# Spreading reciprocal row sums through TensorE: one fp32 value, or two fp16 parts

## The chip, the cores and the metric

The kernel runs on one core of one Trainium2 chip. The core has five engines that run side by side and meet at semaphores: TensorE (PE in the profile, with its weight loads listed as PEld), VectorE (DVE), ScalarE (ACT), GpSimd (POOL) and SyncE (SP), which here only issues transfers. The metric is the time of one execution in microseconds of device time, and less is better. Before the change three runs gave 1891.0, 1888.66 and 1890.4 us, so the median is 1890.4 us.

## The reference, cut to what matters

The program is a chain of eight layers (four pairs of an attention and a feed-forward layer) on x of shape (4, 512, 256). The change is in the seventh, which is this:

```python
# x, context: (4, 512, 256); mask: (4, 512, 512); 16 heads of 64, one shared key/value head
xn = layer_norm(x, ln_g, ln_b);  cn = layer_norm(context, cln_g, cln_b)
q = (xn @ Wq).reshape(b, n, 16, 64).transpose(0, 2, 1, 3) * 64 ** -0.5
k, v = jnp.split(cn @ Wkv, 2, axis=-1)
sim = jnp.einsum('bhid,bjd->bhij', q, k) + mask[:, None, :, :]
attn = jax.nn.softmax(sim, axis=-1)               # e = exp(sim - max), divided by its row sum
out = jnp.einsum('bhij,bjd->bhid', attn, v).transpose(0, 2, 1, 3).reshape(b, n, 1024) @ Wout
val, gate = jnp.split(xn @ W1, 2, axis=-1)
x = x + out + (jax.nn.silu(gate) * val) @ W2      # x here is the layer's own input
```

The kernel doesn't divide the 512 x 512 probabilities. It multiplies the undivided exponentials by v and scales the small product (64 values for each token and head) by the reciprocal of the row sum.

## The kernel before, in words

The seventh stage is `parallel_attention_stage` (its tiles are named l3x_...). It treats the four batches one after the other. A batch has 16 heads and 4 tiles of 128 tokens, so 64 units (UNITS), and four units that share a pair of heads (2 heads, 2 token tiles) make a group; there are 16 groups in a batch (GROUPS) and 64 in the stage. Each engine runs its own list of instructions, written out by loops over a counter u with fixed lags, and nothing is scheduled by a planner. The order on the engines is that of the loops:

- PE, for each u: at even u `scores(b, u)` (L3329 and L3332: scores of two units into PSUM banks u % 3, so they wait until VectorE has taken what stood there two units before); at every fourth u, for the group eight units back, `weigh` (L3358: probabilities times v, in fp32, 8 matmuls of 256 columns) and then `spread_inv` (L3371); then `turn_prob` of unit u - 3 (L3342: four 128x128 fp32 transposes of the probabilities).
- VectorE, for each u: in some batches one piece of the next batch's LayerNorm (`following`, below); the unit's scores plus mask with the row's minimum, into `biased` and `neg_max` (L3554); at u % 4 == 2 `invert` (L3529: the reciprocal of a group's four row sums, 128x4); at every fourth u the copy of one transposed probability tile out of PSUM (L3565, it waits for `turn_prob`); and at every fourth u `scale` (L3536), which multiplies the weighed values by the spread reciprocals.
- ScalarE, for each u: the exponential with its row sum (L3458), the copy of three in four transposed tiles (L3467), and `keep` (L3446), which copies the spread reciprocals out of PSUM into `inv_cols`, since `scale` reads its other operand from PSUM.
- GpSimd: `parts` splits each scaled group into two fp16 parts (L3226, L3228), and `split.chunk` prepares the weights of the last stage.

The row sums lie with tokens on the partitions, but the weighed values have tokens along the free dimension and the 64 head values on the partitions. `spread_inv` bridges the two. It uses the reciprocal of a unit (one column, 128 tokens), repeated 64 times, as the stationary operand, and the 128x128 identity as the moving one, so that 64 partitions each receive the 128 reciprocals in a row. With two heads (`i`, which selects the left or right 64 columns of the array by tile_position) and two token tiles (`j`) that is four matmuls for a group. Both operands are fp32, and each fp32 matmul of this kind appears in the trace as two records: 64 groups have 512 records of L3371.

The LayerNorm of the next batch is cut into six pieces on VectorE, which stand at u = 11, 15, 19, 23, 27 and 31 of batches 0 to 2 (the last batch has none). In this order they are: statistics of x, statistics of the context, normalising x, statistics of the normalised x again, normalising the context, and normalising x again. A statistics piece is L117, L121 and L124, a normalising piece L130 and L133. Each stands after an `invert` and before the next L3554. The piece at u = 4k + 3 falls into the stretch from one `invert` to the next, and this text calls that stretch the group of that piece. In a group VectorE's instructions are, from `invert` on: the piece, L3554 for u % 4 == 3, `scale`, L3554 for u % 4 == 0, the copy L3565, L3554 for u % 4 == 1, and L3554 for u % 4 == 2.

## Time and profile before

| What | Value |
|---|---|
| median of three runs | 1890.4 us |
| the profiled execution, its own time | 1891.6 us |
| its span in the trace | 1889.8 us |
| TensorE's mean granted clock in it | 0.909 |
| PE / DVE / ACT / POOL busy share of the span | 84% / 55% / 45% / 28% |
| stretch of the seventh stage's attention loops (first to last L3371) | 930.9 to 1500.7 us |
| L3371 in the stage | 512 matmul records, 38.8 us busy |

The profiled execution took 1.8 us more than its span, which lies around it, and it was 1.2 us over the median. Busy shares are averages over eight stages with different limits, so they say little about this change. What counts is which engine waits for which inside one group of the seventh stage. A row of the timeline gives the start in us, the duration in us, the engine and line, the operation, the tiles (out<-in), shapes with types, and how many instructions are merged in it; a bracket at the end gives the engine's idle time before it and what ended that. Durations of matmuls overlap (a row's duration ends when the last result is out), so the cost of a block on PE is read from its start to the start of the next block.

### The profile page before, as it was taken

The numbers are of one execution on the slowest core, as the hardware profiler recorded it, in microseconds if no ns is written. First come the engines' busy times: TensorE is split into PE (matmuls) and PEld (weight loads), VectorE is DVE, ScalarE is ACT, GpSimd is POOL, SyncE is SP. The second block draws the span as 40 slices with busy tenths as digits, with TensorE's granted clock in tenths as the row PEclk, the third lists the DMA queues.
The fourth block names the chain that finished last, engine by engine and source line by source line (L and its number), as shares of the span: only waits on it lengthen the run. The fifth ranks groups of instructions, "written<-read, shape, count | busy, mean of one in ns | idle before, by whom it ended". The sixth has DMA issues, their size and how long they took to land. (4 is left out here: it accounts for less than half of the span.)

```text
span 1889.8 us, 30403 instructions
## 1 busy us (share of the span) xinstructions
PE 1583.3 (84%) x10566; PEld 1053.1 (56%) x10566; DVE 1037.6 (55%) x2711; ACT 846.0 (45%) x1756; POOL 529.7 (28%) x570
## 2 busy tenths in 40 slices
PE   5999787873657768984999999999999954999994
PEld 2233366652335546762457556656746634888883
DVE  6543375457685463346784585377366455444443
ACT  2667424122731111323774577277367512555551
POOL 2000120001231043534074047008405405333321
PEclk8999887787878888995999999999999976999997
DMA  3000220021024024765033013004202214677775
GB/s 128 1 1 1 62 76 12 1 90 46 1 103 147 25 75 141 249 214 185 1 119 105 1 61 141 24 1 143 94 1 84 72 49 154 230 233 233 233 226 167
DMA packets 90831, 185.62 MB, mean 98 GB/s; under 512 B 10672, under 2 KB 56368, under 8 KB 90360
## 3 DMA queue, kind: packets, MB, share of 16 engines
q1 hardware_dynamic: 73176, 125.59, 20.4%
q0 software_dynamic: 17536, 58.51, 9.0%
q8 instruction: 67, 1.10, 0.2%
q14 instruction: 52, 0.43, 0.1%
HBM read 145.74 MB, written 44.40 MB: 101 GB/s over the span
## 5 line engine op out<-in xcount | busy, mean ns | idle before, releaser
L3458 ACT ACTIVATE l3x_prob<-l3x_biased,l3x_neg_max 128x512 f32<-128x512 f32 x256 | 183.8, 721 | 39.4 <-DVE l3x_neg_max L3554 36.0
L3554 DVE CUSTOM_DVE_ANT_0 l3x_biased<-ps,l3x_mask 128x512 f32<-128x512 f32 x256 | 173.4, 681 | 14.2 <-PE ps L3332 7.4
L2913 PE MATMUL ps<-l3f_x_hi,l3f_w 128*128 128x256 f16 x1012 | 171.1, 274 | 3.8 <-DVE l3f_x_lo L3040 2.4
L402 ACT ACTIVATE l0x_prob<-ps 128x1024 f32<-128x1024 f32 x128 | 122.5, 1028 | 80.2 <-PE ps L347 80.2
L3342 PE MATMUL ps<-ident,l3x_prob 128*128 128x128 f32 x1024 | 143.6, 284 | 1.4 <-ACT l3x_prob L3458 1.4
L2913 PE MATMUL ps<-l3f_x_lo,l3f_w 128*128 128x256 f16 x506 | 138.7, 274 | 0.0
L3467 ACT ACTIVATE l3x_probT<-ps 128x512 f32<-128x512 f32 x192 | 112.2, 586 | 43.2 <-PE ps L3342 43.1
L3358 PE MATMUL ps<-l3x_probT,l3x_v 128*64 128x256 f32 x1024 | 124.6, 385 | 5.0 <-ACT l3x_probT L3467 5.0
L3342 PEld LDWEIGHTS ps<-ident,l3x_prob 128*128 128x128 f32 x1024 | 112.7, 143 | 28.2 <-issue 22.2
L3029 DVE TENSOR_TENSOR l3f_h<-l3f_silu,ps 128x256 f32<-128x256 f32 x115 | 48.3, 421 | 140.5 <-ACT l3f_silu L2978 140.4
L2913 PEld LDWEIGHTS ps<-l3f_x_hi,l3f_w 128*128 128x128 f16 x1012 | 99.4, 98 | 18.7 <-issue 4.4
L2871 POOL DMA_INDIRECT y_rows<-l3f_y,l3f_y_no x46 | 45.4, 988 | 181.6 <-ACT l3f_y L2987 174.6
L2927 PE MATMUL ps<-l3f_w,l3f_h_hi 128*128 128x256 f16 x552 | 96.2, 274 | 0.0
L3358 PEld LDWEIGHTS ps<-l3x_probT,l3x_v 128*64 128x64 f32 x1024 | 67.8, 136 | 47.3 <-issue 12.0
L3565 DVE COPY l3x_probT<-ps 128x512 f32<-128x512 f32 x64 | 44.2, 690 | 89.7 <-PE ps L3342 88.9
L3329 PE MATMUL ps<-l3x_k_hi,l3x_q 128*128 128x512 f16 x256 | 78.2, 388 | 13.1 <-DVE l3x_neg_max L3554 13.1
L2978 ACT ACTIVATE l3f_silu<-ps 128x256 f32<-128x256 f32 x138 | 52.6, 382 | 81.7 <-PE ps L2913 79.9
L3255 PE MATMUL ps<-l3x_x_hi,l3x_w 128*128 128x512 f16 x256 | 81.6, 380 | 0.0
L3098 POOL TENSOR_TENSOR l3x_raw_parts<-l3x_raw,l3x_raw_parts 128x1088 f16<-128x1088 f32 x32 | 72.1, 2254 | 2.7
L367 PE MATMUL ps<-l0x_prob,l0x_v 128*32 128x512 f32 x512 | 68.0, 604 | 3.0 <-DVE l0x_oT L456 2.5
L3432 ACT ACTIVATE l3x_q<-ps 64x512 f16<-64x512 f32 x64 | 37.8, 591 | 61.0 <-PE ps L3255 60.6
L3226 POOL CAST l3x_o_hi<-l3x_o 128x256 f16<-128x256 f32 x64 | 27.9, 436 | 131.8 <-DVE l3x_o L3536 131.8
(623 smaller groups left out, 3589.4 us busy)
## 6 DMA issues: line engine op xcount, KB each, us to landing
l3f_w<-l3f_parts SPq DMA_DIRECT2D x23, 1408.0 KB, 6.6
l3f_w<-l3f_parts SPq DMA_DIRECT2D x23, 768.0 KB, 6.4
l3x_raw<-in_l3f_weights POOLq DMA_DIRECT2D x32, 544.0 KB, 3.9
l3f_parts<-l3x_raw_parts POOLq DMA_DIRECT2D x32, 544.0 KB, 3.2
l2f_w<-in_l2f_w SPq DMA_DIRECT2D x46, 256.0 KB, 3.2
xs_rows<-in_blank_rows SPq DMA_DIRECT2D x1, 5934.0 KB, 25.1
l2f_xs<-xs_rows SPq DMA_DIRECT2D x23, 258.0 KB, 3.2
l2f_y_in<-y_rows SPq DMA_DIRECT2D x8, 512.0 KB, 7.8
```

Source lines behind the costliest of these rows:

```text
L367: last = nc.tensor.matmul(ps[r:r + 32, AV_BANK, :], values[:, b % 2, j, 4 * g + head, :, :], probs[:, head, :], start=(j == 0 and at == 0) ...
L402: nc.scalar.activation(prob[:, n % KEPT, 2 * h:2 * h + 2, :], ps[:, bank:bank + 2, :], ACT.Sigmoid, scale=0.25).then_inc(prob_ready, 1)
L2913: last = nc.tensor.matmul(ps[:, f % RING, g * N:(g + 1) * N], w13[:, i, part, c * 2 * F + at:c * 2 * F + at + P], x[:, i, c, :], start=(n ...
L2927: last = nc.tensor.matmul(ps[:, 4 + i, j * D:(j + 1) * D], hT[0:m, i, f, j * P:(j + 1) * P], w2[0:m, i, part, f * D:(f + 1) * D], start=(n ...
L3098: G.tensor_tensor(lo, raw, hi, ALU.subtract).then_inc(self.lo_made, 1)
L3255: last = nc.tensor.matmul(out, a, b, start=(begin and n == 0), stop=(end and n == len(passes) - 1))
L3329: nc.tensor.matmul(ps[:, (u + i) % 3, :], q2[:, 2 * hp + i, tile], k_hi[:], start=True, stop=False)
L3342: last = nc.tensor.transpose(ps[:, turned_bank(unit), s * P:(s + 1) * P], prob[:, unit % 4, s * P:(s + 1) * P], core.ident[:])
L3358: last = nc.tensor.matmul(ps[rows, av_bank(group), 0:HALF].rearrange("p (j q) -> p j q", j=2), v[:, s, :], probT[:, group % 2, :, i, s * P ...
L3458: nc.scalar.activation(prob[:, unit % 4, :], biased[:, unit % 4, :], ACT.Exp, scale=-1.0, bias=neg_max[:, u // 4, u % 4:u % 4 + 1], accum_ ...
L3467: nc.scalar.activation(prob_slot(made), ps[:, turned_bank(made), :], ACT.Copy).then_inc(copied[0], 1)
L3554: V.tensor_tensor_reduce(out=biased[:, unit % 4, :], in0=ps[:, u % 3, :], in1=mask[:, u % 8 // 2, :], scale=-1.0, scalar=3.0e38, op0=ALU.a ...
```

## The change

`invert` on VectorE makes, after the reciprocal, its product with 4096 rounded to fp16 (the high part), and then the same product minus the high part, also as fp16 (the low part). Each of the two new instructions works on 128x4 and waits for the semaphore of the one before it. `spread_inv` on PE multiplies the two parts, one after the other into the same PSUM columns, with an fp16 copy of the identity, so a group has eight fp16 matmuls in place of four fp32 ones. `keep` on ScalarE is the same copy with a scale of 1/4096. GpSimd makes the fp16 identity once, at the start of the stage, and PE waits for it before the first group.

```diff
@@ stage set-up
+    LIFT = 4096.0
+        inv_parts = st.sb("inv_parts", [P, 2, GROUPS, 4], F16)
+        ident_half = st.sb("ident_half", [P, P], F16)
@@ gpsimd
             norms(0)
+            G.tensor_copy(ident_half[:], core.ident[:]).then_inc(ident_ready, 1)
@@ tensor, spread_inv
                 pe.wait_ge(inv_ready, group + 1)
+                if group == 0:
+                    pe.wait_ge(ident_ready, 1)
                 for j in range(2):
                     at = HALF + j * P
-                    for i in range(2):
-                        rows = slice(i * HD, (i + 1) * HD)
-                        unit = 2 * j + i
-                        last = nc.tensor.matmul(ps[rows, av_bank(group), at:at + P],
-                                                inv[:, group % GROUPS, unit:unit + 1].to_broadcast([P, HD]), core.ident[:],
-                                                start=True, stop=True, tile_position=(0, i * HD))
+                    for part in range(2):
+                        for i in range(2):
+                            rows = slice(i * HD, (i + 1) * HD)
+                            unit = 2 * j + i
+                            last = nc.tensor.matmul(ps[rows, av_bank(group), at:at + P],
+                                                    inv_parts[:, part, group % GROUPS, unit:unit + 1].to_broadcast([P, HD]),
+                                                    ident_half[:], start=(part == 0), stop=(part == 1),
+                                                    tile_position=(0, i * HD))
@@ scalar, keep
-                nc.scalar.activation(inv_cols[:, group % 2, :], ps[:, av_bank(group), HALF:S], ACT.Copy
-                                     ).then_inc(inv_kept, 1)
+                nc.scalar.activation(inv_cols[:, group % 2, :], ps[:, av_bank(group), HALF:S], ACT.Copy,
+                                     scale=1.0 / LIFT).then_inc(inv_kept, 1)
@@ vector, invert
                 dve.wait_ge(exp_done, 4 * group + 4)
-                V.reciprocal(inv[:, g, :], total[:, g, :]).then_inc(inv_ready, 1)
+                V.reciprocal(inv[:, g, :], total[:, g, :]).then_inc(inv_made, 1)
+                dve.wait_ge(inv_made, group + 1)
+                hi, lo = inv_parts[:, 0, g, :], inv_parts[:, 1, g, :]
+                V.tensor_scalar(hi, inv[:, g, :], LIFT, None, ALU.mult).then_inc(inv_hi, 1)
+                dve.wait_ge(inv_hi, group + 1)
+                V.scalar_tensor_tensor(out=lo, in0=inv[:, g, :], scalar=LIFT, in1=hi, op0=ALU.mult, op1=ALU.subtract
+                                       ).then_inc(inv_ready, 1)
```

PE's list inside one group, before the change (the program's matmuls; an fp32 one of L3358 or L3371 is two records in the trace):

```order
L3329 MATMUL ps<-l3x_k_hi,l3x_q 128x512 x2
L3332 MATMUL ps<-l3x_k_lo,l3x_q 128x512 x2
L3358 MATMUL ps<-l3x_probT,l3x_v 64x256 x8
L3371 MATMUL ps<-ident,l3x_inv 64x128 x4
L3342 MATMUL ps<-ident,l3x_prob 128x128 x8
```

and with the change:

```order
L3334 MATMUL ps<-l3x_k_hi,l3x_q 128x512 x2
L3337 MATMUL ps<-l3x_k_lo,l3x_q 128x512 x2
L3363 MATMUL ps<-l3x_probT,l3x_v 64x256 x8
L3379 MATMUL ps<-l3x_ident_half,l3x_inv_parts 64x128 x8
L3347 MATMUL ps<-ident,l3x_prob 128x128 x8
```

Only the spreading block differs, and it stays between the weighing and the transposes. VectorE's list in a group with a statistics piece of the next batch's LayerNorm (l3x_bn_ctx, l3x_mv_ctx and l3x_var_ctx hold the context's statistics), before the change:

```order
L3554 ISA l3x_neg_max 128x1
L3529 RECIPROCAL l3x_inv<-l3x_total 128x4
L117 BN_STATS l3x_bn_ctx<-l3x_ctx 128x6 x4
L121 BN_AGGR l3x_mv_ctx<-l3x_bn_ctx 128x2 x4
L124 TENSOR_SCALAR l3x_var_ctx<-l3x_mv_ctx 128x4
L3554 ISA l3x_biased,l3x_neg_max<-ps,l3x_mask 128x512
L3554 ISA l3x_neg_max 128x1
L3536 TENSOR_TENSOR l3x_o<-ps,l3x_inv_cols 128x256
```

and with the change:

```order
L3569 ISA l3x_neg_max 128x1
L3538 RECIPROCAL l3x_inv<-l3x_total 128x4
L3541 TENSOR_SCALAR l3x_inv_parts<-l3x_inv 128x4
L3543 SCALAR_TENSOR_TENSOR l3x_inv_parts<-l3x_inv,l3x_inv_parts 128x4
L117 BN_STATS l3x_bn_ctx<-l3x_ctx 128x6 x4
L121 BN_AGGR l3x_mv_ctx<-l3x_bn_ctx 128x2 x4
L124 TENSOR_SCALAR l3x_var_ctx<-l3x_mv_ctx 128x4
L3569 ISA l3x_biased,l3x_neg_max<-ps,l3x_mask 128x512
L3569 ISA l3x_neg_max 128x1
L3551 TENSOR_TENSOR l3x_o<-ps,l3x_inv_cols 128x256
```

The two new instructions stand between the reciprocal and whatever followed it: here the LayerNorm piece, in a group without a piece the next L3554.

## Rows read from the trace of the kernel before

**Rows 1.** The page's second part: TensorE's granted clock, 40 slices.

```profile
PEclk8999887787878888995999999999999976999997
```

**Rows 2.** The answer on line L3371: shortest/median/longest ns, first and last start.

```profile
L3371 PEld LDWEIGHTS ps<-ident,l3x_inv x512: 136/137/138, 930.7 to 1500.5; 128*64 128x64 f32 x171
L3371 PE MATMUL ps<-ident,l3x_inv x512: 272/273/273, 930.9 to 1500.7; 128*64 128x128 f32 x171
```

**Rows 3.** Timeline of PE, a group without a LayerNorm piece (batch 1).

```profile
1153.19 0.61 PE L3371 MATMUL ps<-ident,l3x_inv 128*64 128x128 f32 x8
...
1159.14 0.61 PE L3371 MATMUL ps<-ident,l3x_inv 128*64 128x128 f32 x8
1159.67 1.09 PE L3342 MATMUL ps<-ident,l3x_prob 128*128 128x128 f32 x8
...
1162.54 0.59 PE L3329 MATMUL ps<-l3x_k_hi,l3x_q 128*128 128x512 f16 x2
1163.06 0.39 PE L3332 MATMUL ps<-l3x_k_lo,l3x_q 64*128 64x512 f16 x2
1163.38 1.95 PE L3358 MATMUL ps<-l3x_probT,l3x_v 128*64 128x256 f32 x16
1165.16 0.61 PE L3371 MATMUL ps<-ident,l3x_inv 128*64 128x128 f32 x8
```

**Rows 4.** Timeline of DVE in the same group.

```profile
1162.31 0.17 DVE L3529 RECIPROCAL l3x_inv<-l3x_total 128x4 f32<-128x4 f32 x1
1162.40 0.66 DVE L3554 CUSTOM_DVE_ANT_0 l3x_biased<-ps,l3x_mask 128x512 f32<-128x512 f32 x1
...
1166.39 0.69 DVE L3565 COPY l3x_probT<-ps 128x512 f32<-128x512 f32 x1 [2.06 <-PE ps L3342]
```

**Rows 5.** Timeline of PE in the fourth stage, 16-bit transposes of 128 columns.

```profile
505.57 0.62 PE L1512 MATMUL ps<-l1f_ident,l1f_xq 128*128 128x128 bf16 x8 [0.55 <-DVE l1f_xq L1608]
506.02 0.38 PE L1522 MATMUL ps<-l1f_xqT,l1f_gateT 128*128 128x512 bf16 x1
```

**Rows 6.** Timeline of PEld: loads of 64 columns, 16-bit (one tile), fp32 (two tiles).

```profile
517.26 0.14 PEld L1522 LDWEIGHTS ps<-l1f_xqT,l1f_gateT 128*64 128x64 bf16 x2 [0.42 <-issue]
...
1163.38 0.14 PEld L3358 LDWEIGHTS ps<-l3x_probT,l3x_v 128*64 128x64 f32 x2 [0.23 <-issue]
```

**Rows 7.** Groups by line, PEld: mean ns of one 16-bit load of 64 columns.

```profile
L1522 PEld LDWEIGHTS ps<-l1f_xqT,l1f_upT 128*64 128x64 bf16 x8 | 0.9, 110 | 0.8
```

**Rows 8.** Timeline of DVE in batch 0, groups with LayerNorm pieces.

```profile
950.06 0.69 DVE L3565 COPY l3x_probT<-ps 128x512 f32<-128x512 f32 x1 [0.69 <-PE ps L3342]
...
951.38 0.69 DVE L3554 CUSTOM_DVE_ANT_0 l3x_biased<-ps,l3x_mask 128x512 f32<-128x512 f32 x1
...
953.56 0.38 DVE L121 BATCH_NORM_AGGREGATE l3x_mv_again<-l3x_bn_again 128x2 f32<-128x6 f32 x4
953.98 0.17 DVE L124 TENSOR_SCALAR l3x_var_again<-l3x_mv_again 128x4 f32<-128x4 f32 x1
954.32 0.69 DVE L3554 CUSTOM_DVE_ANT_0 l3x_biased<-ps,l3x_mask 128x512 f32<-128x512 f32 x1 [0.17 <-DVE l3x_var_again L124]
...
955.28 0.68 DVE L3554 CUSTOM_DVE_ANT_0 l3x_biased<-ps,l3x_mask 128x512 f32<-128x512 f32 x1
...
957.41 0.69 DVE L3554 CUSTOM_DVE_ANT_0 l3x_biased<-ps,l3x_mask 128x512 f32<-128x512 f32 x1
...
958.11 2.73 DVE L130 TENSOR_SCALAR l3x_ctx<-l3x_ctx,l3x_mv_ctx,l3x_rstd_ctx 128x256 f32<-128x256 f32 x4
...
962.03 0.68 DVE L3554 CUSTOM_DVE_ANT_0 l3x_biased<-ps,l3x_mask 128x512 f32<-128x512 f32 x1
...
963.87 0.69 DVE L3554 CUSTOM_DVE_ANT_0 l3x_biased<-ps,l3x_mask 128x512 f32<-128x512 f32 x1
...
971.09 0.69 DVE L3554 CUSTOM_DVE_ANT_0 l3x_biased<-ps,l3x_mask 128x512 f32<-128x512 f32 x1
```

**Rows 9.** Timeline of PE in batch 0, the group of the context's normalising.

```profile
962.77 0.60 PE L3329 MATMUL ps<-l3x_k_hi,l3x_q 128*128 128x512 f16 x2 [0.34 <-DVE l3x_neg_max L3554]
```

More of the change, by code:

```diff
@@ L3181, in parallel_attention_stage @@
         inv_ready, inv_spread, inv_kept, scaled = (st.sem(n) for n in ("inv_ready", "inv_spread", "inv_kept", "scaled"))
+        inv_made, inv_hi, ident_ready = st.sem("inv_made"), st.sem("inv_hi"), st.sem("ident_half_ready")
         copied = [st.sem("probT_by_act"), st.sem("probT_by_vector")]
```

## The prediction

> **What bounds the kernel now.** I read the page's slices first, then the answer on the line that changes, then one group of four units on each engine's timeline, and last the groups in which LayerNorm pieces stand. The clock row has 9 in all but two of the slices that hold the attention loops, from 931 to 1501 us [rows 1, 2], and one slice is 47 us. TensorE mostly runs at its upper level, 2.4 GHz, there, so durations can be taken as they stand.
>
> PE paces an ordinary group. The starts of the spreading block are 5.95 and then 6.02 us apart [rows 3], and that alternation repeats through the stage, so a group is 5.98 us on average. VectorE meanwhile waits 2.06 us for PE before its copy L3565 [rows 4]. Inside the group the spreading block takes 1159.67 - 1159.14 = 0.53 us [rows 3]; its exact value lies between that and 0.54. It is followed directly by the transposes, on which VectorE's copy and everything after it hang.
>
> One loop inside the group runs over both engines. PE's scores at 1162.54 could start only when VectorE's L3554 had taken an earlier unit, which it had when the reciprocal behind it started, at 1162.31 [rows 3, 4]. That loop begins at PE's preceding scores, behind the spreading block, so it keeps its length and moves with the block. A shorter block is therefore worth its full difference wherever VectorE is not late for another reason.
>
> In batches 0 to 2 it is. The last L3554 of a group starts at 951.38, 957.41, 963.87 and 971.09 us [rows 8]. The gaps are 6.03, 6.46 and 7.22 us, and in the last two PE waits for VectorE [rows 9]. These are the groups in which the context's normalising and the second normalising of x stand (L130, 2.73 us for the former [rows 8]).
>
> **PE's side of the change.** Four fp32 matmuls, eight records, become eight fp16 ones, so the count of records stays at 512 [rows 2]. The weighing shows how column-tiled fp32 runs: 16 records of 256 columns from 1163.38 to 1165.16, 1.78 us [rows 3], so 0.22 us for two records side by side, one in each half of the array. For 128 columns that is 0.11 us per pair. Four pairs give 0.44 us, and about 0.10 us is left of the 0.53 to 0.54: the step from the half-array tiles back to the whole array. The scores show the same price. From 1162.54 to 1163.06 two full matmuls of 512 columns take 0.52 us, against 0.43 us by the weighing's rate for 16-bit columns (the same 0.22 us per 512), and the row-tiled pair from 1163.06 to 1163.38 takes 0.32 us for one 0.22 us pass [rows 3].
>
> In 16 bits eight matmuls of 128 columns take 506.02 - 505.57 = 0.45 us, 0.056 us each [rows 5]. If the two halves of the array go on working side by side, the new block is 4 x 0.056 + 0.10 = 0.33 us, which is 0.21 us less than before. The bounds are no gain (0.54 us, if something other than columns sets the pair rate) and 0.32 us of gain (if the 0.10 us went too). I take 0.21 us: the columns, the tiles and the step at the end are all on rows.
>
> Whether the loads of the stationary operand keep up is the doubtful part. Two 64-column 16-bit loads to the same tile are together busy for 0.14 us [rows 6], and one of them lasts 0.11 us [rows 7], so the second starts 0.03 us after the first. Two fp32 loads of the weighing to different halves are together busy for 0.14 us as well [rows 6], and one 64-column fp32 load lasts 0.137 us [rows 2], so they run side by side. A load of 0.03 us, or even two in a row, fits into 0.056 us.
>
> The Trainium skill, page "TensorE: Matmul & The Clock Gate", section "LDWEIGHTS (loading the stationary operand)", says otherwise: a load takes its columns divided by 1.2 GHz, 53 ns for 64 columns. Two in a row would then be 107 ns per pair, just what a pair costs now, and by that rule PE would gain nothing. The second load's early start speaks against the rule for 16-bit loads, but no row shows 16-bit loads of both halves.
>
> **VectorE's side.** `invert` grows by a 128x4 TENSOR_SCALAR and a 128x4 SCALAR_TENSOR_TENSOR, each waiting for the one before. The trace has one such linked step: the last L121 ends at 953.56 + 0.38 = 953.94, and L124, which waits for it, starts at 953.98 [rows 8]. A 128x4 instruction lasts 0.17 us [rows 4, 8], so a link is 0.17 + 0.04 = 0.21 us and two are 0.42 us. The lower bound is a link that costs only what the reciprocal costs now, 1162.40 - 1162.31 = 0.09 us [rows 4], so 0.18 us. The upper is the step from L124 to the next L3554, 954.32 - 953.98 = 0.34 us [rows 8], so 0.68 us. I take 0.42 us, since its row has the same kind of wait on the instruction itself.
>
> Queued behind the new pair are the LayerNorm piece if there is one, the next L3554, `scale` and another L3554, and then the copy that waits for PE. In an ordinary group the 2.06 us before the copy cover the 0.42 us. The spreading itself doesn't wait either: the reciprocal stands at 1162.31 and the block at 1165.16 [rows 3, 4], so even with 0.42 us more some 2 us are left.
>
> In the groups with pieces the cover is thinner. There are six per batch in three batches:
> - Three with statistics. The L3554 at 955.28 lets the next scores start 0.74 us later (as 962.03 to 962.77 in the group where PE waits), and the group's last L3554 comes 1.10 us after that (962.77 to 963.87) [rows 8, 9]. That makes 957.12 against the 957.41 seen, 0.29 us of slack. VectorE's own loop is thus 6.03 - 0.29 = 5.74 us. With 0.42 us it is 6.16 us, longer than PE's new 5.77 us, so it sets the pace: 0.16 us more than the present 6.00 (two of 6.02 and one of 5.95) instead of 0.21 us less.
> - One with the first normalising of x. Its copy waits 0.69 us for PE [rows 8]; 0.42 us of new work and PE's 0.21 us fit in, so PE keeps its gain.
> - Two that VectorE already bounds (6.46 and 7.22 us). They grow by the full 0.42 us each.
>
> **The rest.** `keep` is the same instruction with another constant, 128x256, and is priced at nothing; the spread values wait for it in PSUM and ScalarE is idle for part of every group. GpSimd's fp16 identity is one cast before work that waits for ScalarE, and PE's single wait for it comes dozens of microseconds later: nothing, at worst the cast's own fraction of a microsecond once. If that cover were gone it would still be paid once and not 64 times. Behind the stage all engines wait for one another through data, so the last stage moves with it.
>
> **The sum.** Of 64 groups, 49 are PE's: 49 x -0.21 = -10.3 us. Nine statistics groups: 9 x 0.16 = +1.4 us. Six normalising groups that VectorE bounds: 6 x 0.42 = +2.5 us. Together -6.4 us. The profiled execution took 1891.6 us, so it would take 1885.2; it lies 1.2 us over the median of 1890.4 us, which becomes 1884.0 us.
>
> **Rivals.**
> 1. The pair rate doesn't fall. Loads or the issue of eight separate matmuls keep a pair at 0.11 us. For it: no row has 16-bit matmuls in both halves. Against it: the early start of the second load in rows 6. Then PE's 49 groups gain nothing, the nine become 6.16 instead of 6.00 and the six grow by 0.42: +3.9 us, 1894.3 us, slower. It decides from where 49 times the gain is under 3.9 us, a gain below 0.08 us per group, a pair slower than 0.09 us. This also covers the case that the change doesn't do what it says.
> 2. The links are dear, 0.34 us each. For it: the same engine's step in rows 8. Against it: that step goes through a wait of its own and an empty instruction ahead of L3554. The nine grow by 5.74 + 0.68 - 6.00 = 0.42 us, the six by 0.68 us: -10.3 + 3.8 + 4.1 = -2.4 us, 1888.0 us, hardly a difference. Equality with the time before would need 0.84 us for the pair of links.
> 3. The links are cheap, 0.09 us each: the nine then shrink by 0.08 us and the six grow by 0.18, so -10.3 - 0.7 + 1.1 = -9.9 us, 1880.5 us. For it: the reciprocal's 0.09 us. Against it: the new instructions need their predecessor's result, and the one step in rows 8 that does costs more. The Trainium skill, page "VectorE: DVE Perf Modes", section "The DRAIN you can't avoid", says that a semaphore after each instruction costs nothing extra, which would be this case. The 0.04 us between the end of L121 and L124 is against it.
>
> **Chances.** The forecast 0.68 (its own range 1882 to 1887), rival 1 0.10, rival 2 0.12, rival 3 0.10. About 0.2%, 3.8 us, is what a measurement of this kernel can tell from no change. The forecast and rival 3 lie beyond it but for a small edge; rival 2 straddles it. So faster 0.77, same 0.13, slower 0.10. The range of 1880 to 1890 us takes in rivals 2 and 3. It leaves out rival 1 and the block's upper bound (0.32 us in 49 groups with the same losses, 1890.4 - 15.7 + 3.9 = 1878.6 us), to which I give 0.03 out of the forecast's share.
>
> **What would show it.** Right: the spreading block, start to next start, at 0.33 us in all 64 groups; ordinary groups at about 5.77 us; the start of the reciprocal to the next instruction behind the new pair at about 0.51 us instead of 0.09; the three VectorE gaps above at about 6.16, 6.88 and 7.64 us, with PE waiting for neg_max in the statistics groups too. Wrong: a block near 0.54 us (rival 1), links of 0.34 or 0.09 us (rivals 2, 3), PE waiting for the reciprocals, a lower granted clock in the loops, or ordinary groups that don't shorten with the block, which would mean that the loop between scores and L3554 is not behind the block as I read it.

## The result, and the profile after

The changed kernel takes 1883.7 us (median of eight runs, 1882.5 to 1884.8) against 1891.7 us before (eight runs, 1888.7 to 1894.7). The ratio is 0.9957, with a 95% interval from 0.9946 to 0.9968, or 8 us less, between 6 and 10. The forecast was 1884.0 us, from a median before of 1890.4 us (three runs).

The page of the changed kernel has these lines that answer to those before:

```profile
span 1882.2 us, 30533 instructions
PE 1567.8 (83%) x10566; PEld 1039.4 (55%) x10566; DVE 1082.3 (58%) x2839; ACT 847.6 (45%) x1756; POOL 530.1 (28%) x571
PEclk8999987787879888995999999999999977999997
```

PE's count of records is unchanged and PE is busy for less time. VectorE has 128 instructions more and is busy for 45 us more, which is far more than 128 small instructions of 0.17 us (22 us): that is the first sign of what the prediction missed. The clock row differs from [rows 1] in single slices only, and over the attention loops of each of the four batches TensorE's granted clock is 1.00 in both kernels, so the clock has no part in the difference there.

The answer on the changed line, as in [rows 2], now with the waits behind it:

```profile
L3379 PEld LDWEIGHTS ps<-l3x_ident_half,l3x_inv_parts x512: 105/110/110, 929.9 to 1493.3; 128*64 128x64 f16 x171
L3379 PE MATMUL ps<-l3x_ident_half,l3x_inv_parts x512: 219/219/219, 930.1 to 1493.3; 128*64 128x128 f16 x171
  DVE l3x_inv_parts L3543: 0.7, 3
```

PE's weight loads waited 0.7 us in all for the new parts, three times, each time for the last group of a batch. Timeline of PE, the group that answers to [rows 3]:

```profile
1156.53 0.39 PE L3379 MATMUL ps<-l3x_ident_half,l3x_inv_parts 128*64 128x128 f16 x8
1156.85 1.09 PE L3347 MATMUL ps<-ident,l3x_prob 128*128 128x128 f32 x8
...
1162.34 0.39 PE L3379 MATMUL ps<-l3x_ident_half,l3x_inv_parts 128*64 128x128 f16 x8
...
1168.07 0.39 PE L3379 MATMUL ps<-l3x_ident_half,l3x_inv_parts 128*64 128x128 f16 x8
```

The block, start to next start, takes 0.32 us (it was 0.53), and the groups 5.81 and 5.73 us (6.02 and 5.95). Timeline of VectorE in that group, then in batch 0 around the context's normalising, the stretch of [rows 8]:

```profile
1159.48 0.17 DVE L3538 RECIPROCAL l3x_inv<-l3x_total 128x4 f32<-128x4 f32 x1
1159.69 0.17 DVE L3541 TENSOR_SCALAR l3x_inv_parts<-l3x_inv 128x4 f16<-128x4 f32 x1
1159.90 0.16 DVE L3543 SCALAR_TENSOR_TENSOR l3x_inv_parts<-l3x_inv,l3x_inv_parts 128x4 f16<-128x4 f32 x1
1160.04 0.69 DVE L3569 CUSTOM_DVE_ANT_0 l3x_biased<-ps,l3x_mask 128x512 f32<-128x512 f32 x1
...
957.52 0.17 DVE L3538 RECIPROCAL l3x_inv<-l3x_total 128x4 f32<-128x4 f32 x1
957.73 1.32 DVE L3541 TENSOR_SCALAR l3x_inv_parts<-l3x_inv 128x4 f16<-128x4 f32 x1
959.08 0.16 DVE L3543 SCALAR_TENSOR_TENSOR l3x_inv_parts<-l3x_inv,l3x_inv_parts 128x4 f16<-128x4 f32 x1
959.16 2.20 DVE L130 TENSOR_SCALAR l3x_ctx<-l3x_ctx,l3x_mv_ctx,l3x_rstd_ctx 128x256 f32<-128x256 f32 x4
```

And GpSimd at that time:

```profile
956.77 2.25 POOL L3098 TENSOR_TENSOR l3x_raw_parts<-l3x_raw,l3x_raw_parts 128x1088 f16<-128x1088 f32 x1
...
959.96 0.50 POOL L3230 CAST l3x_o_hi<-l3x_o 128x256 f16<-128x256 f32 x1
960.54 0.67 POOL L3232 TENSOR_TENSOR l3x_o_lo<-l3x_o,l3x_o_hi 128x256 f16<-128x256 f32 x1
```

Two links at 0.21 us each are seen in the first group (1159.48, 1159.69, 1159.90). In the second the same TENSOR_SCALAR of 128x4 lasts 1.32 us, up to 959.05, and GpSimd's TENSOR_TENSOR ends at 956.77 + 2.25 = 959.02. VectorE's instruction takes 0.17 us by itself, so it looks as if it had been held until GpSimd was done; e4 below tests that.

The table gives the time from one spreading block to the next, in us, from PE's timeline of each profiled execution. "Statistics" is the third such group of batch 0, "sum" the total of the 60 intervals that lie inside the four batches.

| kernel | ordinary | statistics | context | second of x | sum |
|---|---|---|---|---|---|
| before | 5.95, 6.02 | 5.95 | 6.54 | 7.14 | 357.7 |
| after | 5.74, 5.81 | 6.09 | 7.57 | 7.21 | 353.2 |
| e1 links only | 5.95, 6.03 | 6.09 | 7.58 | 7.22 | 362.8 |
| e2 fp16, no links | 5.74, 5.81 | 5.73 | 6.76 | 7.15 | 346.9 |
| e3 one part | 5.62, 5.70 | 5.67 | 6.84 | 7.15 | 341.7 |
| e4 small GpSimd work | 5.74, 5.81 | 6.09 | 6.49 | 5.73 | 345.5 |
| e5 interleaved | 5.83, 7.10 | 9.35 | 5.83 | 7.12 | 380.8 |
| e6 reciprocal twice | 5.74, 5.81 | 5.95 | 6.84 | 7.15 | 349.5 |
| e7 pieces spread | 5.74, 5.81 | 5.74 | 6.43 | 6.45 | 355.1 |
| e8 the same, before | 5.95, 6.02 | 5.95 | 6.17 | 5.95 | 353.1 |
| e9 early GpSimd | 5.74, 5.81 | 5.74 | 7.96 | 5.73 | 364.8 |
| e10 the same, before | 5.95, 6.02 | 5.95 | 6.88 | 5.95 | 364.9 |
| e11 e5 with e4 | 5.75, 5.83 | 5.77 | 6.73 | 5.75 | 343.9 |
| e12 GpSimd in pieces | 5.74, 5.81 | 6.10 | 7.22 | 7.14 | 351.9 |

(In e7 and e8 LayerNorm's pieces stand elsewhere, so the columns are places in the batch there and not kinds of work. The table leaves out the first statistics group of each batch: 6.02, 6.38 and 6.03 us before and 6.48, 6.24 and 6.24 us in the changed kernel.)

### The profile page after: what moved, and what is told of

Its sections match the earlier page's. It is cut to its first block and busy times, and to the rows that moved or that the text cites. A ratio compares the mean times of both kernels' runs of the same rounds, so it can differ in the third digit from the quotient of the medians.

```text
span 1882.2 us, 30533 instructions
## 1 busy us (share of the span) xinstructions
PE 1567.8 (83%) x10566; PEld 1039.4 (55%) x10566; DVE 1082.3 (58%) x2839; ACT 847.6 (45%) x1756; POOL 530.1 (28%) x571
## 5 line engine op out<-in xcount | busy, mean ns | idle before, releaser
L3569 DVE CUSTOM_DVE_ANT_0 l3x_biased<-ps,l3x_mask 128x512 f32<-128x512 f32 x256 | 174.4, 686 | 11.6 <-PE ps L3337 5.2
L3098 POOL TENSOR_TENSOR l3x_raw_parts<-l3x_raw,l3x_raw_parts 128x1088 f16<-128x1088 f32 x32 | 72.3, 2258 | 2.7
L2927 PEld LDWEIGHTS ps<-l3f_w,l3f_h_hi 128*128 128x128 f16 x552 | 53.7, 97 | 17.8 <-issue 9.7
```

Source lines behind the costliest of these rows:

```text
L2927: last = nc.tensor.matmul(ps[:, 4 + i, j * D:(j + 1) * D], hT[0:m, i, f, j * P:(j + 1) * P], w2[0:m, i, part, f * D:(f + 1) * D], start=(n ...
L3098: G.tensor_tensor(lo, raw, hi, ALU.subtract).then_inc(self.lo_made, 1)
L3569: V.tensor_tensor_reduce(out=biased[:, unit % 4, :], in0=ps[:, u % 3, :], in1=mask[:, u % 8 // 2, :], scale=-1.0, scalar=3.0e38, op0=ALU.a ...
```

## The experiments

The theory after the two traces: the change is the sum of a saving on TensorE (0.21 us in every group that TensorE paces) and a loss on VectorE (two links, and in some groups a hold by GpSimd). The rivals: the saving comes from elsewhere, for instance the clock at the start of batches; the links are free; the long TENSOR_SCALAR has a cause of its own.

**e1, the links alone.** VectorE's side of the change with the fp32 spreading of before:

```diff
-                    for part in range(2):
-                        ... inv_parts[:, part, ...], ident_half[:], start=(part == 0), stop=(part == 1)
+                        ... inv[:, ...], core.ident[:], start=True, stop=True   # as before
```

> Before, with VectorE's two added instructions behind the reciprocal (and TensorE behind the last of them) but with the fp32 spreading of before. Theory: the added instructions cost only where VectorE paces the loop: about +0.11 us in each of 9 groups of 4 units that hold LayerNorm statistics, and about +1.1 us per batch in the pair of groups that normalise (context and second of x), three times; nothing in the other groups, whose TensorE pace stays 5.95 to 6.02 us. Sum about +4.3 us, ratio 1.0023. The uneven split inside the pair (about +1.0 and +0.1) tells a wait on GpSimd's work in the first TENSOR_SCALAR from two plain links of 0.21 us each, which would give +0.42 in each of the six groups and +4.0 in all. Rival: the links are hidden everywhere, ratio 1.000, and what the normalising groups lost in the changed kernel has another cause.

Measured: ratio 1.0019 (1.0010 to 1.0027), +3.6 us. The timeline of VectorE:

```profile
960.30 1.32 DVE L3535 TENSOR_SCALAR l3x_inv_parts<-l3x_inv 128x4 f16<-128x4 f32 x1
961.65 0.16 DVE L3537 SCALAR_TENSOR_TENSOR l3x_inv_parts<-l3x_inv,l3x_inv_parts 128x4 f16<-128x4 f32 x1
961.74 2.20 DVE L130 TENSOR_SCALAR l3x_ctx<-l3x_ctx,l3x_mv_ctx,l3x_rstd_ctx 128x256 f32<-128x256 f32 x4
```

The links cost what was expected, and their loss is uneven inside the pair (+1.04 and +0.08 in the table against before), as in the changed kernel. It doesn't hang on TensorE's part of the change.

**e2, the fp16 spreading alone.** The reciprocal goes straight into the first part:

```diff
-                V.reciprocal(inv[:, g, :], total[:, g, :]).then_inc(inv_made, 1)
-                ... V.tensor_scalar(hi, ...); V.scalar_tensor_tensor(out=lo, ...)
+                V.reciprocal(inv_parts[:, 0, g, :], total[:, g, :]).then_inc(inv_ready, 1)
```

> The changed kernel with the reciprocal written straight into the first fp16 part, unlifted, and the second part set to zero once; the two linked instructions are gone (left out: the rounding remainder of the reciprocal). TensorE does the same eight fp16 matmuls. Theory: the TensorE saving alone, 0.21 us in each of the 58 groups that TensorE paces, and 0 in the six normalising groups that VectorE paces: -12.2 us, ratio 0.9935; the statistics groups fall to 5.74 to 5.81 us. Rival: the gain of the changed kernel comes mostly from elsewhere (clock windows at the start of batches, an earlier start of the loop); then the links' removal gives little and the ratio stays at about 0.996.

Measured: ratio 0.9930 (0.9915 to 0.9944), -13 us. All ordinary groups are 0.21 us shorter and the statistics groups follow TensorE (all but one, of 6.17 us in batch 1). So the spreading is worth -13 us. The links cost +3.6 us with the old spreading (e1) and some 5 us with the new one (the step from this kernel to the changed one), where PE's shorter groups hide less of them; the rival that puts the gain elsewhere falls. One thing came out otherwise: the context group grew from 6.54 to 6.76 us though VectorE has no instruction more. VectorE's timeline there:

```profile
959.91 0.17 DVE L3539 RECIPROCAL l3x_inv_parts<-l3x_total 128x4 f16<-128x4 f32 x1
960.00 2.95 DVE L130 TENSOR_SCALAR l3x_ctx<-l3x_ctx,l3x_mv_ctx,l3x_rstd_ctx 128x256 f32<-128x256 f32 x4
```

The four TENSOR_SCALARs, 2.73 us before [rows 8], take 2.95 us. VectorE now arrives earlier at the same GpSimd instruction: of the four, the first lasts 1.50 us where it was 1.28, and the others are unchanged. The RECIPROCAL in front of them, under the same GpSimd instruction, is not.

**e3, half the matmuls.** As e2, with four matmuls instead of eight:

```diff
-                    for part in range(2):
+                    for part in range(1):
```

> As the run without links, but the second part is not multiplied at all: four fp16 matmuls in the spreading block in place of eight. Theory: the block is two pairs at 0.056 us and 0.10 us of change between tile shapes, 0.21 us, so 0.11 us less than with eight: ordinary groups 5.63 to 5.70 us, and -18 us against before, ratio 0.990. Rival: the 0.32 us of the block is mostly a fixed cost of the change of shapes and not 0.056 per pair; then groups stay at 5.74 to 5.81 and the ratio at 0.9935.

Measured: ratio 0.9906 (0.9892 to 0.9920), -18 us. PE's timeline:

```profile
1160.09 0.28 PE L3379 MATMUL ps<-l3x_ident_half,l3x_inv_parts 128*64 128x128 f16 x4
1160.30 1.09 PE L3347 MATMUL ps<-ident,l3x_prob 128*128 128x128 f32 x8
```

The block is 0.21 us with two pairs and 0.32 us with four. So a pair costs 0.055 us and what is left is 0.10 us, the two terms of the prediction. That the 0.10 us is the step back to the whole array, as the prediction has it, no run isolates. This is the fastest kernel here that keeps the work of all stages. It leaves out the rounding remainder of the reciprocals, which is then of fp16 precision, so it is faster by a weaker computation, and not the same one.

**e4, GpSimd's long instructions cut short.**

```diff
-        G.tensor_copy(hi, raw).then_inc(self.hi_made, 1)
+        G.tensor_copy(hi[:, 0:8], raw[:, 0:8]).then_inc(self.hi_made, 1)
...
-        G.tensor_tensor(lo, raw, hi, ALU.subtract).then_inc(self.lo_made, 1)
+        G.tensor_tensor(lo[:, 0:8], raw[:, 0:8], hi[:, 0:8], ALU.subtract).then_inc(self.lo_made, 1)
```

> The changed kernel, with GpSimd's CAST and TENSOR_TENSOR on the weight chunks cut from 1088 columns to 8 (left out: nearly all of the split of the next stage's weights). Theory: VectorE's 128x4 TENSOR_SCALAR waits for a GpSimd instruction under way on the same memory; with these short it lasts 0.17 us in nearly all of the 64 groups (sum about 11 to 13 us, before 30.8), the normalising TENSOR_SCALARs fall to 1.38 us for four, and the two normalising groups fall from 7.57 and 7.21 us to TensorE's pace of 5.8: about -3.2 us per batch, -9.7 us against the changed kernel, ratio to before about 0.9905. Rival: the long TENSOR_SCALAR has another cause (its own access pattern, issue on VectorE); then it keeps lasting 1.1 to 1.3 us in the normalising groups and the ratio stays at 0.9957.

Measured: ratio 0.9926 (0.9914 to 0.9939), -14 us, where -18 was expected. The groups of VectorE in the answer by line, of this kernel and (second fence) of the changed one, from 930 to 1590 us; columns are busy us and mean ns of one:

```profile
L3544 DVE TENSOR_SCALAR l3x_inv_parts<-l3x_inv 128x4 f16<-128x4 f32 x64 | 12.2, 190 | 2.2
L3546 DVE SCALAR_TENSOR_TENSOR l3x_inv_parts<-l3x_inv,l3x_inv_parts 128x4 f16<-128x4 f32 x64 | 10.8, 169 | 2.2
```

```profile
L3541 DVE TENSOR_SCALAR l3x_inv_parts<-l3x_inv 128x4 f16<-128x4 f32 x63 | 30.6, 486 | 2.2
L3543 DVE SCALAR_TENSOR_TENSOR l3x_inv_parts<-l3x_inv,l3x_inv_parts 128x4 f16<-128x4 f32 x63 | 20.4, 324 | 2.2
```

From 486 and 324 ns to 190 and 169: the cause is GpSimd. The second group of x falls by 1.48 us to TensorE's pace. The context's stays at 6.49, because GpSimd's splitting of the scaled groups, which this kernel keeps, is still there: a TENSOR_SCALAR of 0.57 us at 961.26 ends at 961.83, 0.02 us after GpSimd's L3233 of 0.67 us that began at 961.14. The statistics groups stay at 6.09 us, so what they lost is the links' and not GpSimd's.

**e5, the three small instructions set apart.**

```diff
+                    if u % 4 == 0 and 0 <= u // 4 - 1 < GROUPS:   # behind the copy
+                        invert(b, u // 4 - 1)
...
+                    if u % 4 == 1 and 0 <= u // 4 - 1 < GROUPS:
+                        high_part(b, u // 4 - 1)
                     if u % 4 == 2 and 0 <= u // 4 - 1 < GROUPS:
-                        invert(b, u // 4 - 1)
+                        low_part(b, u // 4 - 1)
```

> The changed kernel, with the three small VectorE instructions set two and more steps of the unit loop apart (reciprocal one step and a half earlier, behind the copy; the TENSOR_SCALAR a step later; the SCALAR_TENSOR_TENSOR where it was), so that each finds its operand long finished. Theory: a link costs 0.21 us only because the next instruction waits for the end of the one before; apart, the two cost about 0.06 to 0.09 us each. The statistics groups fall from 6.09 to about 5.85 us (-2 us in 9 groups), the two normalising groups by 0.25 to 1.0 us each, since the TENSOR_SCALAR no longer meets GpSimd's instruction just ahead of LayerNorm's own; -3 to -5 us against the changed kernel, ratio to before about 0.9935 to 0.994. Rival: the price of a small instruction is its issue, not the wait between them; then the groups stay at 6.09, 7.57 and 7.21 and the ratio at 0.9957.

Measured: ratio 1.0112 (1.0097 to 1.0128), +21 us, and by the two ratios some 29 us slower than the changed kernel. Both expectations were wrong. VectorE, GpSimd and PE in the last batch:

```profile
1455.99 1.51 DVE L3541 TENSOR_SCALAR l3x_inv_parts<-l3x_inv 128x4 f16<-128x4 f32 x1
1457.42 0.68 DVE L3571 CUSTOM_DVE_ANT_0 l3x_biased<-ps,l3x_mask 128x512 f32<-128x512 f32 x1
...
1455.23 2.25 POOL L3098 TENSOR_TENSOR l3x_raw_parts<-l3x_raw,l3x_raw_parts 128x1088 f16<-128x1088 f32 x1
...
1458.17 0.60 PE L3334 MATMUL ps<-l3x_k_hi,l3x_q 128*128 128x512 f16 x2 [1.27 <-DVE l3x_neg_max L3571]
```

The TENSOR_SCALAR is held until GpSimd is done (1457.48) and now has L3571 right behind it, which PE needs at once: PE waits 1.27 us, and of the last batch's groups every second one is of this kind. In the changed kernel such holds in ordinary groups stand ahead of the copy, where VectorE has 1.7 us to spare. The links themselves did become cheap: the second statistics group of each batch, which meets no hold, takes 5.77 us and not 6.09.

The 9.35 us in the table holds one thing more. PE and the granted clock (third number from the end of the second fence, which is the stretch from 963 to 964 us; 1.00 is 2.4 GHz and 0.50 is 1.2 GHz) in the third statistics group of batch 0:

```profile
961.53 0.61 PE L3334 MATMUL ps<-l3x_k_hi,l3x_q 128*128 128x512 f16 x2 [1.89 <-DVE l3x_neg_max L3571]
...
962.40 3.57 PE L3363 MATMUL ps<-l3x_probT,l3x_v 128*64 128x256 f32 x16
```

```profile
963.00:964.00 1.00, 1.00 (x8) 0.59 (x6) 0.83 (x4) 0.00 (x0) 0.92 (x3) 0.50 0.80 318
```

PE had idled for 1.89 us behind the held VectorE, and then, from 963 to 965 us, its clock was at the lower level: the weighing took 3.57 us and not 1.95. In batch 1 PE waited 1.90 us at this place and the clock stayed at 1.00; the interval and the next are 7.72 and 7.38 us there, 9.35 and 5.83 in batch 0, the same sum to 0.1 us. So the fall of the clock moved the loss and added next to nothing to it.

**e6, a second reciprocal in place of the TENSOR_SCALAR.**

```diff
+                V.reciprocal(inv_parts[:, 0, g, :], total[:, g, :])
                 V.reciprocal(inv[:, g, :], total[:, g, :]).then_inc(inv_made, 1)
-                V.tensor_scalar(hi, inv[:, g, :], LIFT, None, ALU.mult).then_inc(inv_hi, 1)
```

> The changed kernel, with the TENSOR_SCALAR replaced by a second RECIPROCAL that writes the first fp16 part straight from the row sums (left out: the lift by 4096); one link fewer. Theory: RECIPROCAL does not wait for GpSimd (0.16 to 0.17 us in all 64 in the changed kernel), so the 1.1 to 1.3 us waits go or move to the SCALAR_TENSOR_TENSOR or to LayerNorm's TENSOR_SCALAR; statistics groups about 5.97 us (-0.12 each), context group about 7.1 us, second of x still about 7.2 us; -2 to -3 us against the changed kernel, ratio about 0.9945. Rival: any small VectorE instruction on SBUF operands waits for GpSimd; then the second RECIPROCAL lasts up to 1.3 us and the context group stays at 7.5 us.

Measured: ratio 0.9946 (0.9932 to 0.9960), -10 us; the interval overlaps that of the changed kernel, so only the trace tells them apart. VectorE in the group of the second normalising of x:

```profile
966.87 0.17 DVE L3538 RECIPROCAL l3x_inv_parts<-l3x_total 128x4 f16<-128x4 f32 x1
966.96 0.15 DVE L3539 RECIPROCAL l3x_inv<-l3x_total 128x4 f32<-128x4 f32 x1
967.14 1.76 DVE L3542 SCALAR_TENSOR_TENSOR l3x_inv_parts<-l3x_inv,l3x_inv_parts 128x4 f16<-128x4 f32 x1
```

Under a running L3098 (966.62 to 968.88) both reciprocals take their usual time, and the SCALAR_TENSOR_TENSOR takes over the hold. The steps show the link, too: 0.09 us between the two that don't wait for each other, 0.18 us to the one that does. The statistics groups are 5.95 us, 0.14 less than with two links.

**e7 and e8, LayerNorm cut into 14 pieces**, with the new and with the old spreading:

```diff
-                attention(b, norms(b + 1) if b + 1 < B else [])
+                attention(b, spread_norms(b + 1) if b + 1 < B else [])   # 14 pieces, u = 11, 15, ... 63
...
-                    norms(b + 1)                          # GpSimd: norm1, normc, norm2
+                    norm1.pool(pool, b + 1)
+                    normc.pool(pool, b + 1)
                 for c in range(split.PER):
+                    if c == 3 and b + 1 < B: norm2.pool(pool, b + 1)
                     split.chunk(pool, b * split.PER + c)
```

> The changed kernel, with the LayerNorm work of the next batch cut into 14 pieces of at most 1.7 us over the loop instead of 6 of up to 3 us. Theory: VectorE then paces no group (or only where GpSimd holds it), all 64 groups run at TensorE's 5.74 to 5.81 us, and the change is worth its full 0.21 us in each: about -13 us against the same arrangement with the old spreading, and about -18 us against before, ratio 0.990 to 0.991. Rival: VectorE's waits for GpSimd and links come back wherever a piece stands, 0.3 us in each of 14 groups; then ratio 0.993.

> The kernel before (fp32 spreading, no links) with the LayerNorm work cut into the same 14 pieces. Theory: only the excess of the six normalising groups goes, (0.55 + 1.2) us three times: -5 us, ratio 0.9972, and the difference to the same arrangement with the changed spreading is -13 us. Rival: cutting the LayerNorm costs as much as it saves (links of its own), ratio 1.000.

Measured: e7 ratio 0.9974 (0.9965 to 0.9983), e8 0.9970 (0.9959 to 0.9981). e8 came as expected; for e7 both theory and rival were too hopeful, and in this arrangement the change is worth nothing. The three statistics groups have gone to TensorE's pace, but from the sixth interval of a batch on e7's are 6.43, 6.45, 6.68, 7.11 and 7.33 us. VectorE in one of them, with GpSimd's L3098 from 979.05 to 981.32:

```profile
977.82 1.18 DVE L3582 TENSOR_SCALAR l3x_inv_parts<-l3x_inv 128x4 f16<-128x4 f32 x1
979.03 0.16 DVE L3584 SCALAR_TENSOR_TENSOR l3x_inv_parts<-l3x_inv,l3x_inv_parts 128x4 f16<-128x4 f32 x1
979.12 2.36 DVE L3520 TENSOR_SCALAR l3x_ctx<-l3x_ctx,l3x_mv_ctx,l3x_rstd_ctx 128x256 f32<-128x256 f32 x1
```

One group has two holds, one behind GpSimd's CAST and one, for a single TENSOR_SCALAR of a quarter of the context, behind the TENSOR_TENSOR. With the old spreading there is only the second, and the slack before the copy mostly covers it. So the new small instructions cost more than their links: each is one more chance to be held.

**e9 and e10, GpSimd's weight chunks begun earlier**, new and old spreading:

```diff
-                if b + 1 < B:
-                    norms(b + 1)
                 for c in range(split.PER):
                     split.chunk(pool, b * split.PER + c)
+                    if b + 1 < B and c == 0: norm1.pool(pool, b + 1); normc.pool(pool, b + 1)
+                    if b + 1 < B and c == 1: norm2.pool(pool, b + 1)
```

> The changed kernel, all its work kept, with GpSimd's three LayerNorm instructions of the next batch moved behind the first and second weight chunk of a batch instead of ahead of all chunks. Before, GpSimd waits for the third LayerNorm's statistics and then works off the chunks and output parts that piled up, back to back, just where VectorE normalises. Theory: with the chunks begun early GpSimd has no backlog in the two normalising groups, the held TENSOR_SCALARs (1.1 to 1.3 us there) fall to 0.17 us and the LayerNorm's own to about 0.41 us each, and the two groups go from 7.57 and 7.21 to about 6.1 us: -2.6 us per batch, -7.7 us against the changed kernel, ratio to before about 0.992. Rival: GpSimd's work only moves, and holds VectorE in other groups that have no room (as in the interleaved run); then the ratio is 0.9957 or above.

> The kernel before with the same reordering of GpSimd's LayerNorm instructions. Theory: only LayerNorm's TENSOR_SCALARs were held there, so the normalising groups fall from 6.54 and 7.14 to TensorE's 5.95 to 6.02 us: -5 us, ratio 0.9973. The difference to the same order with the changed spreading is then what the change is worth where GpSimd does not interfere: -0.21 us in 58 groups less some +0.1 us in 15, about -10 us. Rival: no backlog mechanism, ratio 1.000.

Measured: ratios 1.0029 (1.0019 to 1.0039) and 1.0030 (1.0021 to 1.0040), both slower than before. For e9 the rival was right; for e10 neither was, as its rival had no change. Between the two the change is worth nothing, where -10 us was expected. VectorE and GpSimd in e9:

```profile
948.20 1.19 DVE L3544 TENSOR_SCALAR l3x_inv_parts<-l3x_inv 128x4 f16<-128x4 f32 x1
949.42 0.16 DVE L3546 SCALAR_TENSOR_TENSOR l3x_inv_parts<-l3x_inv,l3x_inv_parts 128x4 f16<-128x4 f32 x1
949.50 3.33 DVE L130 TENSOR_SCALAR l3x_xn<-x_sb,l3x_mv,l3x_rstd 128x256 f32<-128x256 f32 x4
...
948.25 1.11 POOL L3096 CAST l3x_raw_parts<-l3x_raw 128x1088 f16<-128x1088 f32 x1
949.44 2.27 POOL L3098 TENSOR_TENSOR l3x_raw_parts<-l3x_raw,l3x_raw_parts 128x1088 f16<-128x1088 f32 x1
```

The second group of x did fall to 5.73 us. But the freed chunk now meets the first normalising of x, whose group had been TensorE's: its piece takes 3.33 us where it took 1.38. PE waits 2.58 us behind it, its granted clock is then 0.50 from 956 to 958 us, and the interval is 9.98 us. Where GpSimd's work lies matters in both kernels more than what the change does.

**e11, e5 and e4 together.** No new edit.

> The interleaved order of the three small instructions, with GpSimd's CAST and TENSOR_TENSOR on the weight chunks cut to 8 columns (left out: nearly all of the split of the next stage's weights). Theory: the 7.1 us of every second group in the interleaved run are its TENSOR_SCALAR held for 1.5 us by GpSimd ahead of scores that TensorE needs at once; without the long GpSimd instructions all ordinary groups take 5.75 to 5.83 us, the statistics groups too (the links hidden), and the whole is about 1 to 3 us faster than the changed order with small GpSimd instructions (1879.5): ratio 0.991 to 0.992. Rival: the order itself costs (VectorE waits for ScalarE's exponentials); then groups of 7.1 us stay.

Measured: ratio 0.9921 (0.9907 to 0.9935). No group of 7.1 us is left, the ordinary ones are 5.75 and 5.83 and the second and third statistics groups 5.77 us. That settles e5: its loss was GpSimd's hold, and its order hides the links in these groups. By the ratios it isn't told apart from e4 (0.9926), whose order is that of the change; by the intervals it is 1.6 us shorter.

**e12, GpSimd's instructions on a chunk in four pieces**, all work kept:

```diff
+        cuts = [slice(q * self.M // 4, (q + 1) * self.M // 4) for q in range(4)]
-        G.tensor_copy(hi, raw).then_inc(self.hi_made, 1)
+        for q in cuts:
+            last = G.tensor_copy(hi[:, q], raw[:, q])
+        last.then_inc(self.hi_made, 1)   # and the same for the TENSOR_TENSOR
```

> The changed kernel, all its work kept, with GpSimd's CAST and TENSOR_TENSOR on a chunk cut into four instructions of 272 columns each. Theory: VectorE's held instruction waits for the end of the one GpSimd instruction under way, not for the whole chunk; with pieces of 0.3 and 0.6 us it is held at most about 0.6 us, and the normalising groups fall by 0.5 to 1 us each: -3 to -5 us, ratio about 0.9935. Rival: GpSimd keeps the memory port over its whole queue of pieces; then it is held as long as before (1.1 to 1.3 us) and the ratio is 0.996 or, with the added overhead of the pieces, a little above.

Measured: ratio 0.9949 (0.9935 to 0.9962), -10 us, not told apart from the changed kernel's by the intervals. In the trace the held instruction gets in between pieces, though not always behind the first. The 0.59 us below end with the piece under way, the 0.91 us began under the first piece and end with the third:

```profile
962.70 0.59 DVE L3548 SCALAR_TENSOR_TENSOR l3x_inv_parts<-l3x_inv,l3x_inv_parts 128x4 f16<-128x4 f32 x1
963.22 2.57 DVE L130 TENSOR_SCALAR l3x_ctx<-l3x_ctx,l3x_mv_ctx,l3x_rstd_ctx 128x256 f32<-128x256 f32 x4
...
976.86 0.91 DVE L3546 TENSOR_SCALAR l3x_inv_parts<-l3x_inv 128x4 f16<-128x4 f32 x1
```

The TENSOR_SCALARs of the 64 groups last 17.9 us together (30.8 us in the changed kernel), so the theory holds there. But the context group fell only from 7.57 to 7.22 us and the second of x to 7.14: LayerNorm's instructions can now be held again by each further piece. The first two of the context's last 0.88 and 0.79 us, each over a piece of its own, and the four take 2.57 us where it was 2.20. The gain on one line was given back on the next.

## Why the prediction was right, and where not

**The block.** Predicted 0.33 us, measured 0.32 us. The four pairs at 0.056 us and a remainder of 0.10 us are confirmed one by one by e3; what the remainder consists of stays open. The rival of a pair rate that doesn't fall is excluded. By the load rule of the Trainium skill, page "TensorE: Matmul & The Clock Gate", section "LDWEIGHTS (loading the stationary operand)", a pair would have taken 107 ns by estimate; the trace disagrees, with 0.055 us for a pair, two loads included.

**TensorE's groups.** Predicted -0.21 us each. All ordinary groups of all batches show it, 5.95 and 6.02 to 5.74 and 5.81 us, the group of the first normalising of x too. The loop through scores and L3554 did move with the block.

**The links.** Predicted 0.21 us each, measured 0.21, 0.42 for both. From the reciprocal's start to that of the instruction behind the pair it is 0.49 us ahead of a statistics piece and 0.56 us ahead of an L3569, where 0.51 was forecast. The cheap rival (0.09) and the dear one (0.34) are excluded. The Trainium skill, page "VectorE: DVE Perf Modes", section "The DRAIN you can't avoid", says of a row of eight copies that a semaphore after each costs nothing extra. For 128x4 instructions that need each other's results e6 shows otherwise: two reciprocals without a wait between them start 0.09 us apart, the instruction that waits for the second 0.18 us later.

**The nine statistics groups.** Predicted +0.16 us each, 1.4 in all. On VectorE the reasoning held: the last L3569 of the groups up to the third statistics piece of batch 0 starts at 950.74 and 956.91 us, a gap of 6.17 us against 6.16 forecast, and PE waits 0.18 us for neg_max there. From before to after the second and third interval of each batch went by +0.14 or +0.15, and the first ones by +0.46, -0.14 and +0.21, which is 1.4 us together. The total hides two misses: two of three statistics groups took 5.95 us before, not one, and the first ones don't follow the loop of 6.16 us. Why they are longer (e4 has the same 6.48 and 6.24) was not followed up.

**The six normalising groups: the step that failed.** Predicted +0.42 each, +2.5 in all. Measured +1.03 for the context and +0.07 for the second of x, three times, so +3.3 us. On VectorE the two gaps were forecast at 6.88 and 7.64 us and are 7.49 and 7.29. The prediction took the 2.73 us of L130 in [rows 8] for the duration of VectorE's own work. A large part of it was a hold by GpSimd: L130's four instructions took 1.35 us for the first normalising of x in the same trace, and with GpSimd's chunk work cut short (e4) they take 1.73 us for the context and 1.58 for the second of x. The new TENSOR_SCALAR ahead of it took over that hold, and L130 came later into GpSimd's next instructions. VectorE's rows of the kernel before, the first normalising of x and the second, and then the changed kernel's for the second:

```profile
946.14 1.35 DVE L130 TENSOR_SCALAR l3x_xn<-x_sb,l3x_mv,l3x_rstd 128x256 f32<-128x256 f32 x4
...
964.58 3.48 DVE L130 TENSOR_SCALAR l3x_xn<-l3x_xn,l3x_mv_again,l3x_rstd_again 128x256 f32<-128x256 f32 x4
```

```profile
965.22 1.15 DVE L3541 TENSOR_SCALAR l3x_inv_parts<-l3x_inv 128x4 f16<-128x4 f32 x1
966.40 0.16 DVE L3543 SCALAR_TENSOR_TENSOR l3x_inv_parts<-l3x_inv,l3x_inv_parts 128x4 f16<-128x4 f32 x1
966.48 2.17 DVE L130 TENSOR_SCALAR l3x_xn<-l3x_xn,l3x_mv_again,l3x_rstd_again 128x256 f32<-128x256 f32 x4
```

The account closes: for the second of x two links 0.42, the hold 1.15 - 0.17 = 0.98, and L130 3.48 - 2.17 = 1.31 less, together +0.09 (seen: +0.07). For the context 0.42 + (1.32 - 0.17) - (2.73 - 2.20) = +1.04 (seen: +1.03). The Trainium skill, page "SBUF — State Buffer", section "SBUF: two separate sides", has the rule: VectorE and GpSimd share a pair of ports as an exclusive lock. A VectorE instruction in a mode that uses both ports, or one with two SBUF inputs while GpSimd reads SBUF, waits until the GpSimd instruction that came first is done. The traces agree as to the waiting, with 1.32 us for 128x4 elements; in which mode a TENSOR_SCALAR ran they don't show. I should have applied it before, since the row of 2.73 us against 1.35 us was there to be seen.

**PE waiting for the parts.** Named as a sign of an error, and present in small: 0.7 us of its weight loads, in three places, none of which shows as a longer interval. One further interval that the prediction gave to TensorE, the eleventh of the last batch, is 6.09 us and not 5.74. VectorE's row there is this:

```profile
1468.34 0.69 DVE L3569 CUSTOM_DVE_ANT_0 l3x_biased<-ps,l3x_mask 128x512 f32<-128x512 f32 x1 [0.38 <-issue]
```

VectorE waited 0.38 us for nothing that the profile shows. The same interval is 0.35 us too long in e1, e4, e6, e7, e9 and e12 too, that is in every kernel with added instructions on VectorE right behind one another, and in none of the others (before, e2, e3, e5, e8, e10, e11). It came with the change, then, and e4 has it without GpSimd's long instructions. What VectorE waits for there stays open.

**The sum.** The 60 intervals add to -4.5 us, and the last block of each batch, behind the last interval, to 4 x -0.21 = -0.8: -5.3 us, where -6.4 was predicted. The 0.8 us too much in the normalising groups and the 0.35 us of the interval above are the difference. The measured 8 us is larger than that, by 2.7 us. The two profiled executions, 1891.6 and 1884.0 us, are 7.6 us apart, and their traces say where the rest lies: 0.8 us ahead of the first spreading block (it starts at 930.9 and 930.1 us), 1.9 us between the batches (70.6, 70.6 and 70.6 us against 69.1, 70.2 and 70.6 from one batch's last block to the next one's first), and 0.5 us behind the last block; 0.8 us of this are the last blocks, counted above. So 2.3 us lie where the change alters nothing but one cast. The same stretches differ between kernels that are alike there: in the fourteen profiles of this case the first block starts at 929.0 to 934.9 us, and the stretches between batches take 69.0 to 71.5 us. I take the 2.3 us for such differences; no run shows it. The last 0.4 us is the distance between the profiled executions and the medians.

So the closeness of the forecast, 1884.0 us against 1883.7, is luck in good part. The losses were put 1.1 us too small, which some 2.7 us from outside the working more than made up for, and the median before was 1.3 us higher in eight runs than in the three that the forecast started from.

**The chances.** Faster by over 0.2% is what came. The reserve kept for dear links was in the right place, on VectorE in the groups with LayerNorm, but for another reason.

## What to carry to other kernels

A small instruction on VectorE costs its link (0.21 us here) only where VectorE paces, but one that reads SBUF twice or is a plain SBUF-to-SBUF TENSOR_SCALAR can also be held for the rest of a GpSimd instruction; put it where the engine has slack behind it, and look at what follows it, before pricing it. When the same instruction on a line has two durations in a trace (1.35 and 2.73 us for four), look for GpSimd beside it: moving either engine's work moves the hold and rarely removes it. And take both sides of a change apart (e1 and e2 here): each came within about 1 us of its expectation, though the sum alone could have been explained in several ways.

## What the runs showed of the hardware

- Which of VectorE's instructions GpSimd holds, in the changed kernel's attention stage. Of those that ran wholly under one GpSimd CAST or TENSOR_TENSOR, 34 RECIPROCALs all took 0.17 us, 15 copies out of PSUM 0.69 us, 10 TENSOR_TENSORs with one operand in PSUM 0.42 us and 42 of L3569 0.67 to 0.69 us: none was held. Of the 34 TENSOR_SCALARs of 128x4 from SBUF to SBUF that started under such an instruction, 28 took 0.26 to 1.86 us; the other six, at their plain 0.17 us, had started in its last 0.09 us. Three SCALAR_TENSOR_TENSORs that started under one took 2.23 us.
- Three more SCALAR_TENSOR_TENSORs (at 984.26 us and twice more) started 0.36 us ahead of a GpSimd CAST, while GpSimd issued a transfer (L3082), and took 1.47 to 1.49 us, to 0.03 us behind the end of the CAST.
- A held instruction of 128x4 ends 0.02 to 0.04 us after GpSimd's (957.73 + 1.32 against 959.02).
- GpSimd isn't always ahead for as long as its queue has pieces: with pieces of about 0.4 and 0.7 us VectorE mostly got in behind the one under way (e12), at the price of a new hold by the next piece.
- Column-tiled 16-bit matmuls of 128 columns run side by side in the two halves at 0.055 us a pair, their loads hidden.
- TensorE's granted clock fell from 1.00 to 0.50 (963 to 965 us) after PE had idled 1.89 us behind VectorE in batch 0 of e5, and stayed at 1.00 after an idle time of 1.90 us at the same place in batch 1.
